# Attention block on 8 cores: matmuls for the row maxima on 65 rows of the array instead of 64

**Profile.** The page is one execution under the profiler, slowest core; times in us unless marked ns, Lnnn a source line. Parts: engine busy times, 40 slices in busy tenths (PEclk is TensorE's granted clock), DMA queues, the critical chain, the costliest instruction groups (busy, mean ns, idle before and its releaser), DMA issues.

```text
span 859.7 us, 11203 instructions; the slowest of 8 cores (851.9 to 859.7 us)
## 1 busy us (share of the span) xinstructions
PE 742.9 (86%) x4007; PEld 571.2 (66%) x4007; DVE 601.9 (70%) x1155; ACT 425.7 (50%) x772; POOL 339.3 (39%) x273
## 2 busy tenths in 40 slices
PE   0279999987679698999899899899899899969898
PEld 0057766663379577868668678777777777836676
DVE  6987799998755467467767767657776676768922
ACT  4566676744354346355455445435635634546610
POOL 3710000000244337446646646535645653346510
PEclk9999999997889899699999999699999999977899
DMA  8960000000200200200200200010020000080002
GB/s 246 313 199 2 2 1 1 1 1 1 98 1 2 74 1 1 74 0 1 72 3 1 69 5 1 27 47 1 2 73 1 1 0 1 2 293 1 1 0 99
DMA packets 30615, 36.91 MB, mean 43 GB/s; under 512 B 1472, under 2 KB 26080, under 8 KB 29280
## 3 DMA queue, kind: packets, MB, share of 16 engines
q1 hardware_dynamic: 30560, 36.20, 13.9%
HBM read 32.00 MB, written 4.19 MB: 42 GB/s over the span
## 4 chain that ended last, share of the span: by engine, by line
PE 49%; DVE 25%; issue 13%; POOL 9%; ACT 2%; DMA 1%; SPq 0%; DVEq 0%; POOLq 0%; ACTq 0%
PE banks L1034 20%; DVE mask L605 7%; PE banks L1167 5%; PE banks L1070 4%; PE banks L1184 4%; POOL prob_low L330 4%; PE banks L1113 3%; POOL w_low L306 3%; PE banks L1118 2%; PE banks L1098 2%; PE banks L1100 2%; POOL scale L324 2%; PE banks L985 1%; DVE tot L635 1%; DVE prob_sum L804 1%
## 5 line engine op out<-in xcount | busy, mean ns | idle before, releaser
L330 POOL TENSOR_TENSOR prob_low<-prob,prob_high 128x512 fp32r<-128x512 f32 x128 | 179.6, 1405 | 132.0 <-PE banks L1118 108.8
L1034 PE MATMUL banks<-w_high,xh 128*128 128x256 f32 (+1 forms) x512 | 175.5, 343 | 33.3 <-DVE values L754 16.9
L1034 PE MATMUL banks<-w_low,xh 128*128 128x256 f32 (+1 forms) x512 | 171.9, 336 | 0.0
L1034 PE MATMUL banks<-w_high,xl 128*128 128x256 f32 (+1 forms) x512 | 170.8, 334 | 0.0
L445 ACT ACTIVATE prob_high<-banks 128x512 fp32r<-128x512 f32 x128 | 76.8, 600 | 158.2 <-PE banks L1100 157.6
L1034 PEld LDWEIGHTS banks<-w_high,xh 128*128 128x128 f32 x512 | 105.6, 206 | 46.5 <-DVE values L754 18.5
L491 ACT ACTIVATE mask<-keys,state 128x3584 bf16<-128x3584 f32 (+1 forms) x32 | 98.7, 3083 | 46.3 <-DVE state L640 43.7
L790 DVE TENSOR_REDUCE half_max<-banks 128x1 f32<-128x512 f32 x128 | 85.9, 683 | 45.2 <-PE banks L1070 44.7
L804 DVE TENSOR_TENSOR prob_sum<-prob_sum,prob 128x512 f32<-128x512 f32 x112 | 109.6, 978 | 4.6 <-ACT prob L450 3.9
L1034 PEld LDWEIGHTS banks<-w_high,xl 128*128 128x128 f32 x512 | 105.3, 206 | 7.6 <-issue 7.0
L1034 PEld LDWEIGHTS banks<-w_low,xh 128*128 128x128 f32 x512 | 106.5, 208 | 5.5 <-issue 4.7
(11 more groups left out here) (185 smaller groups left out, 1277.1 us busy)
## 6 DMA issues: line engine op xcount, KB each, us to landing
w_full<-in_L_cond_W_qkv SPq DMA_DIRECT2D x24, 512.0 KB, 7.5
wemb<-in_L_cond_W_emb SPq DMA_DIRECT2D x1, 8192.0 KB, 33.4
x_full<-in_L_cond_W_out SPq DMA_DIRECT2D x8, 512.0 KB, 9.3
x_own<-in_x SPq DMA_DIRECT2D x4, 512.0 KB, 7.8
x_rest<-in_x SPq DMA_DIRECT2D x4, 512.0 KB, 12.5
x_scr<-x_own SPq DMA_DIRECT2D x1, 2048.0 KB, 7.7
residual<-x_scr SPq DMA_DIRECT2D x1, 2048.0 KB, 17.4
out_x<-residual SPq DMA_DIRECT2D x8, 256.0 KB, 3.6
```

The costliest lines, as they stand in the source:

```text
L330: e.tensor_tensor(prob_low[:, w % 2, :], prob[:, w % 2, :], prob_high[:, w % 3, :].bitcast(F32), ALU.subtract).then_inc(t_lo, 1)
L1034: i = e.matmul(proj(t)[:, a0:3 * P], a[:, k, t * P:(t + 1) * P], b[gp % 2][:, k, a0:3 * P], start=(n == 0), stop=(n == TILE_MM - 1), skip_ ...
```

**Starting point.**

| What | Value |
| --- | --- |
| Time, median of 3 runs | 862.43 us |
| The profiled execution's own time | 861.41 us |
| Its span on the slowest core | 859.7 us |
| TensorE matmul busy | 742.9 us (86%) |
| VectorE busy | 601.9 us (70%) |
| ScalarE busy | 425.7 us (50%) |
| GpSimd busy | 339.3 us (39%) |
| Maximum matmuls, L1070, 64 rows | 128, mean 529 ns |
| Score matmuls, L1098, 65 rows | 128, mean 437 ns |

**Reference program.**

```python
x = x + _L0_cond_ref(fside, cond[:, None, :], x, 10240)   # top-k mask per batch
# then an attention layer with a conditioned norm (16 heads of 64):
xn = _rms_norm(x, g_norm) * (1.0 + scale) + shift
q, k, v = split(xn @ W_qkv)
q = _rms_norm(q, g_q)
k = _rms_norm(k, g_k)
logits = einsum('bhqd,bhkd->bhqk', q, k) * d ** (-0.5)
attn = softmax(logits, axis=-1)
o = einsum('bhqk,bhkd->bhqd', attn, v)
x = x + o + o @ W_out
```

**Patch.**

`maximum` multiplies 65 rows instead of 64. Row 64 of the keys is -1, so row 64 of the queries is set to zero before the first maximum matmul of each pair (`zero_row`, on VectorE; in the loop in slot 1 of the pair before). The setting of row 64 of the second key buffer, `minus_row(1)`, moves from slot 8 to slot 1 of the first pair, and TensorE's wait for it from `scores` to `maximum`.

```diff
+            def zero_row(gp):
+
+                e.memset(pair_a[gp % 2][DH:DH + 1, :, 0:HALF].bitcast(F32), 0.0).then_inc(c_zero, 1)
...
             minus_row(0)
+            zero_row(0)
...
+                    if gp == 0 and s == ZERO:
+                        minus_row(1)
+                    if prepares(gp) and s == ZERO:
+                        zero_row(gp + 1)
...
-                    if gp == 0 and s == T:
-                        minus_row(1)
...
                 (hh, c, q), a = PEAKS[m], pair_a[gp % 2]
...
+                if m == 0:
+                    e.wait_ge(c_zero, gp + 1)
+                    if gp < 2:
+                        e.wait_ge(c_minus, gp + 1)
...
-                e.matmul(banks[:, MAXB + m % 2, :], a[0:DH, hh, q * P:(q + 1) * P], a[0:DH, hh, cols(1 + c)],
+                e.matmul(banks[:, MAXB + m % 2, :], a[0:DH + 1, hh, q * P:(q + 1) * P],
+                         a[0:DH + 1, hh, cols(1 + c)],
                          start=True, stop=True).then_inc(m_mm, 1)
...
-                    if gp < 2:
-                        e.wait_ge(c_minus, gp + 1)
```

More of the change, by code:

```diff
@@ L189, in cond_block @@
     d_out = [sem(f"d_store{c}") for c in range(2)]
-    c_pool, c_caps, c_par, c_parT, c_cnd, c_gain, c_minus = (
-        sem(n) for n in ("c_pool", "c_caps", "c_par", "c_parT", "c_cnd", "c_gain", "c_minus"))
+    c_pool, c_caps, c_par, c_parT, c_cnd, c_gain, c_minus, c_zero = (
+        sem(n) for n in ("c_pool", "c_caps", "c_par", "c_parT", "c_cnd", "c_gain", "c_minus", "c_zero"))
     k_max, k_exp, k_key, k_cond, k_prod, k_pool, k_high, k_done = (
@@ L224, in cond_block @@
     PEAKS_OWN = {0: (12,), 1: (13,), 2: (14, 15)}
-    SUM0, SUM1, WIDEN, SHARE_OUT, ROW0, ROW1, HEADS_SPLIT = 8, 0, 1, 2, 14, 3, 9
+    SUM0, SUM1, WIDEN, SHARE_OUT, ROW0, ROW1, HEADS_SPLIT, ZERO = 8, 0, 1, 2, 14, 3, 9, 1
     W_SPLIT = {0: 0, 1: 1, 2: 2, 4: 3, 5: 4, 6: 5, 7: 6, 8: 7}
```

**Predicted.** TensorE was taken to bound the head pairs; at most 51 us removed at 128 maxima, less 16 us lost to waits, leaves 35 us off: 827 us, 8 times in 10 between 812 and 844.

**Effect.** New time over old: 0.9626, so faster.

The changed kernel takes 830.57 us (median of 4 runs, 829.47 to 831.35) against 862.83 us (4 runs, 862.06 to 863.27) for the kernel before beside it: 32.3 us less, a ratio of 0.9626 with a 95% interval of 0.9609 to 0.9643. In some executions of any of these kernels the cores of one die run longer at a lower granted clock; medians and ranges here count them, ratios leave them out.

What follows compares the result with a forecast made beforehand.

Steps and rivals of the forecast that it cites:

- The cause: Around each 64-row maximum matmul on TensorE: 0.20 + 0.11 + 0.09 = 0.40 us too much; 65-row maxima should run in 0.23 us.
- The removed time: TensorE time saved at the 128 maximum matmuls by using 65 rows: at most 51 us.
- The loss: A third of the 51 us, 16 us, goes to TensorE's waits, with VectorE above 80% busy in a 60 us pair.
- The zeroing: One added setting of 1,024 elements per pair on VectorE: 0.9 us, 7 us in all, where VectorE is not known last.
- The way to the other side: VectorE paces the maxima slots, all 51 us become waits, the clock halves once more per pair: about 868 us; slower 0.03.

**Why the prediction was right, and where its terms were off.**

The forecast of 827 us (812 to 844) held: 830.57 us.

**The cause was right: TensorE pays about 0.20 us each time the number of rows in use goes from 65 or more to 64, or back.** The prediction blamed the 64 rows of the maximum matmuls, which stand between matmuls on 128 or 65 rows. Beyond the 0.23 us of its 512 columns such a maximum cost 0.09 us ahead of it, 0.20 us at it and 0.11 us behind it; on 65 rows the step at it is 0.23 us, like that of the scores. With 64 rows put back and every other part of the change kept the kernel took 864.22 us, so all of the 32.3 us come from the row count. With each maximum issued twice in a row on 64 rows, 0.34 us passed between the two starts and 0.32 us to the matmul behind them, 0.66 together where a single one takes 0.43. The second adds its columns alone: 64 rows are not slow, the change to and from them is. On 48 rows the kernel took 865.35 us with the same steps as on 64.

The weight loads show where the time goes. First the kernel before, a maximum and the matmul behind it; then the changed kernel:

```profile
500.43 0.18 PEld L1070 LDWEIGHTS banks<-pair_a 64*128 64x128 f32 x1 [0.25 <-issue]
500.86 0.19 PEld L1113 LDWEIGHTS banks<-prob_high,values 128*128 128x128 f32 x1 [0.25 <-issue]
...
488.33 0.19 PEld L1081 LDWEIGHTS banks<-pair_a 65*128 65x128 f32 x1
488.50 0.19 PEld L1123 LDWEIGHTS banks<-prob_high,values 128*128 128x128 f32 x1
```

On 64 rows both loads start only with their own matmuls (500.43 and 500.86). On 65 rows each starts 0.17 to 0.23 us ahead of its matmul (488.50 and 488.73), under the matmul before it. That fits the prediction's picture of an array that drains and then loads its weights in the open. The Trainium skill, "TensorEngine Tiling (Array Packing)", Key Properties, says that changing the tiling mode drains TensorE; if the number of rows in use picks the mode, the runs agree, with 0.40 us for a change there and back.

**The removed time was mis-sized: 45.2 us, not 51.** The forecast called 51 us, 0.40 us for every maximum, a bound, but then subtracted the loss from it as if all of it were there. The matmuls' busy time fell by 45.2 us. By the start times (less idle) of the 128 maxima on the slowest core, the steps at them fell from 58.5 to 38.2 us, those ahead from 39.8 to 29.7, those behind from 39.0 to 27.2: 42.2 us in all, 0.33 each. Not every maximum gains in full. Where the matmul behind it is the one on 64 columns, the step behind was 0.28 us, 0.05 too much and not 0.11. And where TensorE had waited before it, a maximum on 65 rows also loads its weights in the open: behind an idle stretch of 0.35 us such a maximum started at 490.17 together with its weight load, and the next matmul 0.34 us later, not 0.23.

Part of the 45.2 us is the clock, which the sum left out. Between the first and the last maximum TensorE stood at 1.2 GHz for 91.8 us in the kernel before and for 79.2 us in the changed one (means of the eight cores). Half of the difference, an estimated 6 us, is what the kernel gains by that; no run separates it from the rows.

**The loss was right in size, but not for its reason, so the size was partly luck.** Of the 51 us 16 were let go to waits; TensorE's idle time rose by 15.1 us. On the slowest cores the waits for the reductions of the maxima grew from 9.9 to 15.7 us, for the values from 16.9 to 19.4, for the low halves of the weights on GpSimd from 10.7 to 12.5, for `head_fine` on VectorE from 1.9 to 5.2. The forecast reasoned by load: VectorE above 80% in a pair of 60 us. Its own figures give less: 70% of 66 us with the zeroing's 0.9 is 47 us, 78% of 60. It also counted waits at VectorE alone, though between 400 and 680 us the kernel before waited 2.9 us for GpSimd's low halves too. Measured in one pair of the changed kernel, VectorE was busy for 47.1 us of 61.9, 76%. In slot 0 it is order, not load. There the chain of the changed kernel runs like this (start us, us, what):

```profile
499.33 1.75 POOL scale L324
...
501.14 1.62 issue
502.77 0.69 DVE half_max L790
503.46 0.04 issue
503.50 0.79 PE banks L1081
```

The reduction that frees TensorE's bank stands on VectorE behind a multiplication (1.74 us) that has to wait for GpSimd's power (1.75 us). That chain was not made shorter, and TensorE, which arrives earlier, waits 1.94 us here where it waited 1.18 before. With the reductions alone shortened, from 0.68 to 0.28 us each, the kernel on 65 rows took 822.38 us, 8.2 less, though the intervals of the two ratios overlap a little. As means of the eight cores the waits for the reductions fell from 16.5 to 10.0 us and the idle time by only 4.4, so the other waits grew by 2.1; the rest of the gain came with the clock, 64.2 us at 1.2 GHz and not 79.2. What share GpSimd's part has in the waits was not tried.

**The zeroing was right.** An estimated 0.9 us was 0.91 us, and without it from the third pair on the kernel took 829.69 us: VectorE had time for it in that slot.

**The way to the other side** needed waits that swallow all 51 us and a clock that falls once more per pair. Of the waits 15.1 us came. The clock did not fall but rose: the medians of the two dies are 0.922 and 0.922 in the kernel before, 0.932 and 0.926 in the changed one. Within a kernel it still moves the pairs. Two neighbouring pairs of the changed kernel (window, us, busy us of PE, PEld, DVE, ACT, POOL, granted clock, DMA share, GB/s):

```profile
464.81:526.68 61.87, 55.25 (x313) 49.11 (x312) 47.08 (x76) 32.93 (x77) 37.93 (x28) 0.94 0.10 26
526.68:590.43 63.75, 56.87 (x313) 50.53 (x312) 45.94 (x76) 32.92 (x77) 37.74 (x28) 0.92 0.10 26
```

Here the pair at a granted clock of 0.92 takes 1.9 us more than the one at 0.94. The kernel before had such pairs too, one of 70.1 us at 0.86 beside one of 65.5 us at 0.95.

**What to carry to other kernels.**

Look at the steps from start to start around a matmul with few rows, ahead of it and behind it, not at its own duration alone: a 64-row matmul between matmuls on more rows cost 0.40 us for the two changes beside 0.23 us of columns. Where a spare row exists, one zero row in one operand makes it 65 rows and this cost goes; otherwise put the matmuls on few rows next to each other, so that a change is paid once for several. Then count on TensorE meeting the next chain: here a 45.2 us cut came out as 30.1 us on the slowest core, because TensorE then stood idle for 15.1 us more, above all behind VectorE and GpSimd.

**What the runs showed of the hardware that was not expected.**

- Half of the columns cost nothing of the kind. A matmul on 128 rows and 64 columns stands between full ones in every slot, with steps of 0.22 and 0.24 us. The Trainium skill, "TensorEngine Tiling (Array Packing)", Available Configurations, lists 128 by 64 among the tiling configurations. Whether this matmul runs in that configuration no row tells; in this kernel only the row side paid. From the kernel before:

```profile
520.59 0.39 PE L1113 MATMUL banks<-prob_high,values 128*128 128x512 f32 x1
520.81 0.40 PE L1118 MATMUL banks<-prob_low,values 128*64 128x512 f32 x1
521.05 0.39 PE L1098 MATMUL banks<-pair_a 65*128 65x512 f32 x1
```

- Less work on VectorE did not make the kernel on 64 rows faster. With each reduction of the maxima reading 128 of 512 columns it took 869.12 us, a ratio of 1.0045 to the kernel before (1.0003 to 1.0087): on its slowest core three stretches of 68 us ran at a granted clock of 0.87, while core 0 kept 0.94 to 0.95 and took 65.2 us per pair. What tips a core into the one or the other was not tried.
- The Trainium skill, "Trainium Kernel Development and Optimization", Performance Expectations, calls matmul busy time a bad metric for how close a kernel is to roofline and the busy share of the weight loads a good one. The traces agree: matmul busy fell from 86% to 84% while the kernel became faster, and the weight loads rose from 66% to 69%.
